# GpSimd's decay products of the delta stage issued once for both heads of a pair

## The edit

At every level GpSimd issued four operations for the first head and then the same four for the second. It now issues each of the four once, over both heads, so that an operation has twice the elements. The same is done at the entry (s = 0). Each operation counts its semaphore up once and no longer twice, and the waits on these semaphores on TensorE and ScalarE are adapted; those on TensorE for the first head's matmuls now stand for both heads. GpSimd's wait for TensorE's products is now for those of both heads. VectorE's code and TensorE's matmuls are as before.

```diff
             "dve", a_conv=6 * KTAPS, a_less=PB, a_sp=3 * PB, a_nrm=PB, a_nrm_k=PB, b_init=1, b_m=2 * LEVELS, b_got=2 * (LEVELS + 1), b_tm=2 * LEVELS, b_t2=2 * (LEVELS - 1), c_r=NC_ - 1,
             c_s=PB * (NC_ - 1), c_nrm=PB, c_add=KC)
         a_sq, a_ks, b_kd, b_qd, b_ks, b_dec, c_gate = tallies(
-            "pool", a_sq=4, a_ks=PB, b_kd=2 * (LEVELS + 1), b_qd=2 * (LEVELS + 1), b_ks=2 * LEVELS, b_dec=2 * LEVELS, c_gate=PB)
+            "pool", a_sq=4, a_ks=PB, b_kd=LEVELS + 1, b_qd=LEVELS + 1, b_ks=LEVELS, b_dec=LEVELS, c_gate=PB)
         w_high = [Tally(signals(f"dl_w_high{m}")) for m in range(D_MATS)]
         w_low = [Tally(signals(f"dl_w_low{m}")) for m in range(D_MATS)]
         given["act"] += w_high
@@ -1428,10 +1428,10 @@
                             pe.wait_ge(*a_nrm.at(i, b + 1))
                             pe.wait_ge(*b_got.at(i - 1, 2 * LEVELS + b + 1))
                         else:
-                            pe.wait_ge(*b_kd.at(i, n - 1))
-                            pe.wait_ge(*b_qd.at(i, n - 1))
+                            pe.wait_ge(*b_kd.at(i, s))
+                            pe.wait_ge(*b_qd.at(i, s))
                             if s >= 2:
-                                pe.wait_ge(*b_ks.at(i, n - 3))
+                                pe.wait_ge(*b_ks.at(i, s - 1))
                             pe.wait_ge(*b_got.at(i, n - 1))
                         for c in range(OC0 if s == 0 else 0, NC_):
                             at = slice(b * T + c * CH, b * T + (c + 1) * CH)
@@ -1490,7 +1490,7 @@
                         mm.then_inc(c_turned.sem, 1)
                 if s == 0 and k < PB:
                     b = k
-                    pe.wait_ge(*b_ks.at(i, 2 * (LEVELS - 1) + b + 1))
+                    pe.wait_ge(*b_ks.at(i))
 
                     pe.wait_ge(*c_add.at(i - 1, b + 1))
                     for c in range(NC_ - 1):
@@ -1648,10 +1648,10 @@
                     act.wait_ge(*a_nega.at(i))
                     act.wait_ge(*a_sp.at(i, 3 * (b + 1)))
 
-                    act.wait_ge(*b_dec.at(i - 2, 2 + b))
-                    act.wait_ge(*b_ks.at(i - 2, 2 + b))
-                    act.wait_ge(*b_kd.at(i - 2, 4))
-                    act.wait_ge(*b_qd.at(i - 2, 4))
+                    act.wait_ge(*b_dec.at(i - 2, 1))
+                    act.wait_ge(*b_ks.at(i - 2, 1))
+                    act.wait_ge(*b_kd.at(i - 2, 2))
+                    act.wait_ge(*b_qd.at(i - 2, 2))
                     nc.scalar.activation(dec[p][0][:, tok(b)], soft[:, b, :], ACT.Exp, scale=nega[:, 1, b:b + 1]).then_inc(a_dec.sem, 1)
 
             def logs_next(i, s, k):
@@ -1947,37 +1947,36 @@
             def Bp(i, s, k):
                 p = i % 2
                 if k == 0 and s <= LEVELS:
-                    for b in range(PB):
-                        l = s - 1
-                        pool.wait_ge(*b_kk.at(i, 2 * s + b + 1))
-                        keys, queries = kq[p][:, 0, tok(b)], kq[p][:, 1, wanted(b)]
-                        if s == 0:
-
-                            pool.wait_ge(*a_dec.at(i, b + 1))
-                            pool.wait_ge(*a_ks.at(i, b + 1))
-                            nc.gpsimd.tensor_tensor(keys, keys, dec[p][0][:, tok(b)], ALU.mult).then_inc(b_kd.sem, 1)
-                            nc.gpsimd.tensor_tensor(queries, queries, dec[p][0][:, wanted(b)], ALU.mult).then_inc(b_qd.sem, 1)
-                            continue
-                        half = 1 << l
-                        nb = T // (2 * half)
-                        d = dec[p][l][:, b * 2 * nb:(b + 1) * 2 * nb].rearrange("p (n two) -> p n two", two=2)
-                        pool.wait_ge(*b_kd.at(i, 2 * s + b - 1))
-                        pool.wait_ge(*b_qd.at(i, 2 * s + b - 1))
-                        if l:
-                            pool.wait_ge(*b_dec.at(i, 2 * (l - 1) + b + 1))
-                            pool.wait_ge(*b_ks.at(i, 2 * (l - 1) + b + 1))
-
-                        def halves_of(ap, which):
-                            return ap.rearrange("p (n two h) -> p n two h", two=2, h=half)[:, :, which, :]
-
-
-                        nc.gpsimd.tensor_tensor(halves_of(keys, 1), halves_of(keys, 1), bcast(d[:, :, 0], 2, half), ALU.mult).then_inc(b_kd.sem, 1)
-                        nc.gpsimd.tensor_tensor(halves_of(queries, 1), halves_of(queries, 1), bcast(d[:, nb // 2:, 0], 2, half), ALU.mult).then_inc(b_qd.sem, 1)
-                        first = halves_of(ks[p][:, tok(b)], 0)
-                        nc.gpsimd.tensor_tensor(first, first, bcast(d[:, :, 1], 2, half), ALU.mult).then_inc(b_ks.sem, 1)
-                        if l == LEVELS - 1:
-                            pool.wait_ge(*c_s.at(i - 2))
-                        nc.gpsimd.tensor_tensor(dec[p][l + 1][:, b * nb:(b + 1) * nb], d[:, :, 0], d[:, :, 1], ALU.mult).then_inc(b_dec.sem, 1)
+                    l = s - 1
+                    pool.wait_ge(*b_kk.at(i, 2 * s + PB))
+                    keys, firsts_of = kq[p][:, 0, :], ks[p][:]
+                    queries = kq[p][:, 1, :].rearrange("p (b t) -> p b t", b=PB)[:, :, HALF_T:T]
+                    if s == 0:
+                        pool.wait_ge(*a_dec.at(i))
+                        pool.wait_ge(*a_ks.at(i))
+                        nc.gpsimd.tensor_tensor(keys, keys, dec[p][0][:], ALU.mult).then_inc(b_kd.sem, 1)
+                        late = dec[p][0][:].rearrange("p (b t) -> p b t", b=PB)[:, :, HALF_T:T]
+                        nc.gpsimd.tensor_tensor(queries, queries, late, ALU.mult).then_inc(b_qd.sem, 1)
+                        return
+                    half = 1 << l
+                    nb = T // (2 * half)
+                    d = dec[p][l][:].rearrange("p (n two) -> p n two", two=2)
+                    late = d.rearrange("p (b n) two -> p b n two", b=PB)[:, :, nb // 2:, 0]
+                    pool.wait_ge(*b_kd.at(i, s))
+                    pool.wait_ge(*b_qd.at(i, s))
+                    if l:
+                        pool.wait_ge(*b_dec.at(i, l))
+                        pool.wait_ge(*b_ks.at(i, l))
+
+                    seconds = keys.rearrange("p (n two h) -> p n two h", two=2, h=half)[:, :, 1, :]
+                    nc.gpsimd.tensor_tensor(seconds, seconds, bcast(d[:, :, 0], 2, half), ALU.mult).then_inc(b_kd.sem, 1)
+                    asked = queries.rearrange("p b (n two h) -> p b n two h", two=2, h=half)[:, :, :, 1, :]
+                    nc.gpsimd.tensor_tensor(asked, asked, bcast(late, 3, half), ALU.mult).then_inc(b_qd.sem, 1)
+                    first = firsts_of.rearrange("p (n two h) -> p n two h", two=2, h=half)[:, :, 0, :]
+                    nc.gpsimd.tensor_tensor(first, first, bcast(d[:, :, 1], 2, half), ALU.mult).then_inc(b_ks.sem, 1)
+                    if l == LEVELS - 1:
+                        pool.wait_ge(*c_s.at(i - 2))
+                    nc.gpsimd.tensor_tensor(dec[p][l + 1][:], d[:, :, 0], d[:, :, 1], ALU.mult).then_inc(b_dec.sem, 1)
 
             def Cp(i, s, k):
                 if s == NC_ + 1 and k < PB:
```

## The program it belongs to

```python
def step(S, inp):
    q_t, k_t, v_t, ge_t, b_t = inp
    S = S * ge_t[..., None]
    kv = jnp.einsum('bhk,bhkv->bhv', k_t, S)
    upd = (v_t - kv) * b_t[..., None]
    S = S + jnp.einsum('bhk,bhv->bhkv', k_t, upd)
    o_t = jnp.einsum('bhk,bhkv->bhv', q_t, S) * scale
    return (S, o_t)
```

## The kernel as it stood

| | |
|---|---|
| time, median of 3 executions | 1089.2 us (1076.77 to 1089.48) |
| the profiled execution, span of its slowest core | 1082.8 us (cores 1065.9 to 1082.8) |
| PE (TensorE matmul), busy | 931.2 us, 86% |
| DVE (VectorE), busy | 648.4 us, 60% |
| ACT (ScalarE), busy | 565.6 us, 52% |
| POOL (GpSimd), busy | 574.4 us, 53%, 765 instructions |
| mean granted TensorE clock, the two dies | 0.905 and 0.895 of full speed |

### Profiler output for the unedited kernel

One profiled execution on the slowest core, in us unless ns is written; L12 is line 12 of the kernel. 1 busy time (PEld: TensorE's weight loads), 2 busy tenths in 40 slices (PEclk: granted clock), 3 DMA queues, 4 the chain that ended last, 5 costly groups with the idle time before them and its releaser, 6 DMA issues. The chain is left out here.

```text
span 1082.8 us, 16502 instructions; the slowest of 8 cores (1065.9 to 1082.8 us)
## 1 busy us (share of the span) xinstructions
PE 931.2 (86%) x4919; PEld 732.3 (68%) x4919; DVE 648.4 (60%) x1350; ACT 565.6 (52%) x1262; POOL 574.4 (53%) x765
## 2 busy tenths in 40 slices
PE   5965999999959999865899997989889888889768
PEld 2424777777637777533788886878778777779656
DVE  3353444555435444566977779787887988765211
ACT  3734444444334555356475664757657476654332
POOL 0101433444304666414887779697878968776100
PEclk8866888999978999985787889999999999999858
DMA  6002255211002000033010111001010011000000
GB/s 193 2 1 68 68 157 161 71 40 59 2 0 70 1 1 1 0 102 101 8 45 20 45 21 55 2 20 56 20 56 20 1 55 31 1 11 1 2 0 10
DMA packets 16746, 42.70 MB, mean 39 GB/s; under 512 B 4066, under 2 KB 7266, under 8 KB 15730
## 3 DMA queue, kind: packets, MB, share of 16 engines
q1 hardware_dynamic: 16660, 41.65, 13.1%
HBM read 41.35 MB, written 0.29 MB: 38 GB/s over the span
## 5 line engine op out<-in xcount | busy, mean ns | idle before, releaser
L1974 POOL TENSOR_TENSOR dl_kq<-dl_kq,dl_dec 128x256 f32<-128x256 f32 x112 | 91.7, 819 | 73.6 <-PE dl_k L1443 73.6
L1443 PE MATMUL dl_k<-dl_kq,dl_ks 128*128 128x128 f32 (+1 forms) x896 | 118.0, 285 | 11.7 <-POOL dl_ks L1977 10.6
L1443 PEld LDWEIGHTS dl_k<-dl_kq,dl_ks 128*128 128x128 f32 x896 | 112.6, 201 | 15.0 <-issue 12.7
L756 POOL TENSOR_TENSOR att_prob<-att_prob,att_inv 128x128 f32<-128x128 f32 (+1 forms) x64 | 46.0, 719 | 88.2 <-DVE att_inv L780 86.8
L1977 POOL TENSOR_TENSOR dl_ks<-dl_ks,dl_dec 128x256 f32<-128x256 f32 x112 | 90.5, 808 | 0.0
L1408 PE MATMUL dl_a<-XN_part,dl_w_part 128*128 128x512 f32 (+2 forms) x384 | 88.0, 373 | 0.6 <-ACT dl_vtok L1607 0.6
L1860 DVE TENSOR_TENSOR dl_tm<-dl_tm,dl_t 128x256 f32<-128x256 f32 x112 | 46.3, 414 | 44.3 <-PE dl_t L1478 43.8
L568 PE MATMUL att_lin<-XN_part,att_qk_part 128*128 128x512 f32 x192 | 64.2, 475 | 9.9 <-ACT att_qk_part L661 9.9
L1408 PEld LDWEIGHTS dl_a<-XN_part,dl_w_part 128*128 128x128 f32 x384 | 64.5, 209 | 7.9 <-ACT dl_vtok L1607 1.0
L1045 POOL TENSOR_TENSOR moe_up_part<-moe_up,moe_up_part 128x512 fp32r<-128x512 f32 x25 | 31.9, 1279 | 65.8 <-ACT moe_up_part L993 65.8
L1451 PE MATMUL dl_t<-mats,dl_t 128*128 128x128 f32 x192 | 40.6, 310 | 30.4 <-DVE dl_t L1863 30.2
(11 more groups left out here) (276 smaller groups left out, 2426.2 us busy)
## 6 DMA issues: line engine op xcount, KB each, us to landing
dw_proj<-in_delta_w SPq DMA_DIRECT2D x8, 1152.0 KB, 5.8
att_w<-in_attn_w SPq DMA_DIRECT2D x16, 512.0 KB, 3.6
moe_up<-in_ff_up SPq DMA_DIRECT2D x5, 1024.0 KB, 7.3
dl_beta<-beta_rows SPq DMA_DIRECT2D x16, 256.0 KB, 4.1
moe_down<-in_ff_down SPq DMA_DIRECT2D x5, 512.0 KB, 8.8
dw_out<-in_delta_w SPq DMA_DIRECT2D x8, 256.0 KB, 5.8
moe_up<-in_ff_up SPq DMA_DIRECT2D x1, 1280.0 KB, 8.0
memory_w<-in_l0w SPq DMA_DIRECT2D x1, 1024.0 KB, 10.0
```

Source lines behind the costliest of these rows:

```text
L756: nc.gpsimd.tensor_tensor(part, part, inv[:, u % 2, i:i + 1].broadcast_to([P, (i + 1) * P]), ALU.mult).then_inc(normed.sem, 1)
L1443: mm = nc.tensor.matmul(bank_k[b][:, c * CH:c * CH + reads * HALF], ks[p][:, at], second, start=True, stop=True)
L1974: nc.gpsimd.tensor_tensor(halves_of(keys, 1), halves_of(keys, 1), bcast(d[:, :, 0], 2, half), ALU.mult).then_inc(b_kd.sem, 1)
```

## Expected

TensorE was taken to set the pace in the delta stage, with about 9 us of waits for GpSimd returnable. Taking 1 us won at first levels and 3 us for GpSimd's shorter backlog, it predicted 1085 us, range 1073 to 1095.

## Timing with the edit

The kernel now needs 1.4% more time.

| | before | after |
|---|---|---|
| median | 1089.34 us (1076.77 to 1123.7, 4 runs) | 1099.56 us (1096.06 to 1104.11, 4 runs) |
| profiled execution, slowest core | 1082.8 us | 1100.4 us |
| POOL busy, instructions | 574.4 us, 765 | 502.8 us, 525 |
| DVE busy, instructions | 648.4 us, 1350 | 669.5 us, 1350 |
| PE busy | 931.2 us | 928.4 us |

The kernel became slower: the ratio is 1.0142, with a 95% interval of 1.0085 to 1.0199, about 15 us. (The ratio leaves out executions in which some cores ran at a lower clock than the others, and the medians of the table do not, which is why they lie closer together.) GpSimd lost 71.6 us of work and VectorE, whose instructions are the same in number and order, took 21.1 us more.

The account below looks back on a forecast made before the run.

Parts of the forecast that it names:

- What bounds the stage: Delta stage: TensorE sets the pace, waiting 29.1 us for VectorE; shorter GpSimd returns about 9 us at the key products.
- What the change saves on GpSimd: GpSimd busy time: about 0.20 us per merged pair, 48 us off 574, most of it falling into idle time.
- The first level of each pair: First level of each head pair: TensorE's last matmuls end 0.7 us later or 0.9 us earlier than 784.42.
- over eight pairs that is 6 us lost to 7 us won: First levels summed over eight pairs of heads: late and early cases set against each other, taken as 1 us won.
- shorter backlog: GpSimd's queue in front of its other work: gets shorter, 3 us won, the prediction's own estimate.
- two lengths: Merged products at the first level: 5.3 us with three merges saving 0.6, or 3.7 us at mean lengths.
- The way to the other side: Lost head overlap, 1.1 us at start and end, exposed at two levels per pair: about 1115 us; slower had 0.05.

## Review

### Why the prediction was wrong

The prediction was 1085 us with a range of 1073 to 1095, no change that counts; measured were 1099.56 us, a ratio of 1.0142. The change did stay within 2%, but it went the other way and beyond the range.

**The cause of the outcome.** VectorE is held by GpSimd instructions that became longer (0.81 to 1.28 us on average for the product of the keys times beta), just ahead of the state copy for which TensorE waits in step 2 of each turn. From TensorE's key products of step 1 to its first product with the new state it took 9.66 us before and 11.86 after; VectorE's own instructions in between grew by 2.19 us; TensorE's wait for the state copy grew from 0.6 to 3.51 us in every middle turn of all eight cores. With only one of GpSimd's four products cut in two again, at two levels, that stretch became 11.3 us and the wait 2.63. With all of them cut in two and the changed order kept, the wait for the state copy vanished and on two cores nine of ten middle turns took 63.5 to 65.2 us, against 64.9 to 65.2 on one of them before and 65.9 to 67.7 in the changed kernel. From the first to the last of VectorE's copies into dl_tm (line 1845, once a turn), seven turns, the eight cores took 442.3 to 447.0 us before, 455.5 to 456.4 after, 446.0 to 452.7 with that one product cut in two, and 441.4 to 452.0 with all of them cut. The time of whole executions does not separate the last two kernels from the changed one or from each other (ratios 1.0124 and 1.0121 with intervals of 0.01 and more to each side); the traces do.

**What bounds the stage: half right.** It said that TensorE sets the pace, and that a shorter GpSimd can return only what TensorE waits for it, 9 us. That held: the wait fell to 6.0 us. But it counted the waits for VectorE (29.1 us at line 1451) and then asked only what the change does to GpSimd.

**What the change saves on GpSimd: right in kind, too small in size.** It took 0.20 us a merged pair and 48 us in all, from the mean of another line (1439 ns for 512 elements). Measured were 0.41 us for a pair of key products and 71.6 us in all. It fell into idle time, as was said: 73.6 us of it ahead of the key products became 162.9.

**The first level of each pair, on GpSimd's side: right.** It gave the end of the key products of step 2 as 0.7 us later to 0.9 us earlier. They end 0.73 us earlier (8.35 us after the start of the stretch, before 9.08).

**The step that failed.** From there the sum went straight to the end, "over eight pairs that is 6 us lost to 7 us won", plus 3 us for a shorter backlog, as if the end of the key products released what sets the turn. What TensorE waits for next is the state copy on VectorE, and the sum has no term for what longer GpSimd instructions do to VectorE. There was a sign of it: a key product took 1.10 us at this place against a mean of 0.82, and the prediction gave the merged products two lengths for it, but asked only what that does to GpSimd. The missing term is 2.9 us more waiting for VectorE in a turn; less the 0.7 us gained from GpSimd, the stretch is 2.2 us longer. The five middle turns of core 2 became 0.7 to 2.8 us longer, 10.4 us together, and all seven turns 9.2 to 13.4 us longer, by core. The 3 us that the sum took as won for the shorter backlog show in no run.

**The way to the other side: the direction, not the cause.** It named lost overlap of the two heads, for 1115 us. That cost is real where the head-by-head order stays: the kernel before with nothing but the changed waits came out 2.4% slower (interval 1.3 to 3.6%), with 3.76 us of waiting for GpSimd in a turn. In the changed kernel that wait was 0.67 us: the new order of the operations, with one instruction for each head, still left 2.66 us of it, and merging took away the rest.

The Trainium skill, "SBUF — State Buffer", section "Who interferes with whom", says that VectorE and GpSimd share a port pair, that copies and `tensor_scalar` can enter a mode of VectorE that needs it, and that whichever engine issues first then has the pair for its whole instruction while the other one blocks. The trace agrees: on core 3 each of the 14 first taps of the key convolution (a `tensor_scalar`) in the delta stage ended 0.28 to 0.29 us after the end of the GpSimd instruction beside it, before the change and after. In which mode the tap ran, the trace does not say.

### What to carry to other kernels

Merging instructions on GpSimd shortens its own work and lengthens the time for which one of them can hold VectorE. So look up what VectorE does beside each merged instruction, and whether TensorE waits for that; if it does, the merge is paid there even if GpSimd has idle time in plenty. When both an order and a set of waits change, price them together: the waits alone cost 2.4% here, while with the new order and the merged products TensorE waited less for GpSimd at the key products than before, 6.0 us against 9.0.

### What the runs showed of the hardware that was not expected

Two kinds of VectorE instruction beside a GpSimd one did not run slower by a share but were put off to a fixed point. On core 3, in both kernels, the first tap of the key convolution took from 0.46 to 1.40 us and always ended 0.28 to 0.29 us behind the end of the GpSimd instruction; the copy into dl_tm (128x1024) took from 0.76 to 1.80 us and ended 0.55 us behind it in all 16 cases.

The longer wait is also followed by a lower clock of TensorE. Stretches after the change (core 1), then of before at the same place (core 4): length, busy us and count of PE, PEld, DVE, ACT and POOL, the granted clock of TensorE, and the DMA's busy share and GB/s:

```profile
791.30:794.80 3.50, 0.00 (x0) 0.00 (x0) 3.46 (x6) 0.63 (x1) 3.42 (x3) 0.92 0.00 0
794.80:796.80 2.00, 2.00 (x7) 1.81 (x8) 1.96 (x2) 0.00 (x0) 2.00 (x3) 0.50 0.00 0
796.80:798.80 2.00, 2.00 (x12) 1.67 (x11) 1.93 (x3) 0.56 (x1) 1.49 (x2) 0.79 0.02 4
```

```profile
784.50:786.00 1.50, 0.99 (x6) 0.93 (x7) 1.47 (x5) 0.00 (x0) 1.50 (x3) 1.00 0.00 0
786.00:788.00 2.00, 1.99 (x13) 1.49 (x11) 1.93 (x3) 0.60 (x1) 2.00 (x3) 1.00 0.00 0
```

After the 3.5 us in which TensorE did nothing, the granted clock is 0.50, its level of 1.2 GHz, for some 3 us, and the next four products with the state take 1.22 us (line 1513) where they took 0.71. Before, after a wait of 0.59 us, the clock is 1.00 there. The kernel before has such half-clock spells at other places of its turns, on core 3 even two in a turn of 64.8 us. After the change, on all eight cores, the four middle turns with a second spell took 67.0 to 67.8 us and the one with a single spell 65.9. In the kernel with only the product of the keys times beta cut in two, on cores 2 to 7, the middle turns with a second spell took 66.8 to 67.1 us and the others 65.1 to 65.4. So some 1.6 us of a turn go with the second spell here, though not in the kernel before. How much of the loss is this clock and how much the wait alone was not separated.
